# Splitting the source node as 64 x 98 instead of 49 x 128 in a one-hot graph sum

### Which function is being tuned?

```python
def _weighted_mean_agg(ft, w, src, dst, n_nodes):
    m = ft[src] * w[:, None]
    msum = jax.ops.segment_sum(m, dst, num_segments=n_nodes)
    wsum = jax.ops.segment_sum(w, dst, num_segments=n_nodes)
    safe = jnp.where(wsum > 0, wsum, 1.0)
    return jnp.where((wsum > 0)[:, None], msum / safe[:, None], 0.0)

h = jnp.maximum(_layernorm(x, axis=-1), 0.0)
neigh1 = _weighted_mean_agg(h, edge_weight, src, dst, n)
neigh2 = _weighted_mean_agg(h, edge_weight, dst, src, n)   # the sum "back", to the source nodes
x = x + gru(neigh1 @ W1.T, neigh2 @ W2.T, h)
x = x + gcn_twice(x, src, dst)        # layer 2: uses the same lists of edges
# layers 3 and 4 use lists of their own
```

### Which lines change?

The source node is split as 64 parts of 98 nodes. In a cell's product the weights of TensorE are the 128 codes (64 parts x 2 destinations) and the moving matrix has the 98 places, now the one that carries the edges' weights. A product takes 128 partitions x 98 columns, where it took 98 x 128. The tensor in DRAM keeps its size, with rows of 98 numbers instead of 128; its loads keep their shape. The part is found as a shifted product with 2675. The list stage makes both splits: the new one goes to SBUF, the old one to DRAM (`cell_save`), from where the node stage loads it for layer 2.

```diff
+HI = 64
+LOW = -(-BUCKETS * P // HI)
+CODES = GRP * HI
-    turn_save = dram("turn_save", (NBATCH, HALF, KEYS, P), F32)
+    turn_save = dram("turn_save", (NBATCH, HALF, CODES, LOW), F32)
+    cell_save = dram("cell_save", (P, 2, CELLS), BF16)
 # stage_lists, SyncE
+                        for at in range(LG):
+                            sp.wait_ge(taken, at + 1)
+                            sp.dma_start(cell_save[:, :, at * P:(at + 1) * P], next_cell[:, at % 4, :, :]).then_inc(cells_out[at % 4], 16)
 # stage_lists, VectorE, per group of four tiles
-                            v.tensor_copy(key_g, src_i[:, 0, 0:m, :])
-                            v.tensor_copy(low_g, src_i[:, 1, 0:m, :])
+                            both = key[:, b, :, 0:m, :]
+                            v.tensor_copy(key[:, b, 1, 0:m, :], src_i[:, 0, 0:m, :])
+                            v.tensor_copy(low[:, b, 1, 0:m, :], src_i[:, 1, 0:m, :])
                             v.tensor_scalar(here[:, 0, 0:m, :], rel[:, 0:m, :], 0.0, None, ALU.is_equal)
                             then(v.tensor_scalar(here[:, 1, 0:m, :], rel[:, 0:m, :], 1.0, None, ALU.is_equal))
+                            v.tensor_scalar(src_i[:, 0, 0:m, :], e[:, :, 0, :], 2675.0, None, ALU.mult)
                             then(v.tensor_tensor(here[:, 0, 0:m, :], here[:, 0, 0:m, :], here[:, 1, 0:m, :], ALU.add))
-                            then(v.scalar_tensor_tensor(out=key_g, in0=key_g, scalar=1.0, in1=here[:, 0, 0:m, :],
+                            then(v.tensor_scalar(src_i[:, 0, 0:m, :], src_i[:, 0, 0:m, :], 17, 126, ALU.arith_shift_right, ALU.bitwise_and))
+                            then(v.tensor_copy(key_g, src_i[:, 0, 0:m, :]))
+                            then(v.scalar_tensor_tensor(out=low_g, in0=key_g, scalar=-float(LOW // 2), in1=e[:, :, 0, :], op0=ALU.mult, op1=ALU.add))
+                            then(v.scalar_tensor_tensor(out=both, in0=both, scalar=1.0, in1=here[:, 0, 0:m, :].unsqueeze(1).to_broadcast([P, 2, m, P]),
                                                         op0=ALU.add, op1=ALU.mult))
-                            v.scalar_tensor_tensor(out=key_g, in0=here[:, 1, 0:m, :], scalar=1.0, in1=key_g, op0=ALU.mult,
-                                                   op1=ALU.add).then_inc(keys_made, 1)
+                            v.scalar_tensor_tensor(out=both, in0=here[:, 1, 0:m, :].unsqueeze(1).to_broadcast([P, 2, m, P]), scalar=1.0, in1=both,
+                                                   op0=ALU.mult, op1=ALU.add).then_inc(keys_made, 1)
 # stage_lists, TensorE: five transposes a tile instead of three, two tiles in flight instead of four
+                                if at >= 2:
+                                    pe.wait_ge(taken, at - 1 if at < LG else max(at - 3, LG))
 # stage_lists, ScalarE
-                                s.copy(key_tab[:, cols], pt[at % 4][:, 0:P])
-                                s.copy(lo_tab[:, cols], pt[at % 4][:, P:2 * P])
-                                s.copy(w_tab[:, cols], pt[at % 4][:, 2 * P:3 * P]).then_inc(taken, 1)
+                                s.copy(cell_tab[:, :, cols], pt[at % 2][:, 0:2 * P].rearrange("p (k t) -> p k t", k=2))
+                                if at >= 4:
+                                    s.wait_ge(cells_out[at % 4], 16 * (at // 4))
+                                s.copy(next_cell[:, at % 4, :, :], pt[at % 2][:, 2 * P:4 * P].rearrange("p (k t) -> p k t", k=2))
+                                s.copy(w_tab[:, cols], pt[2 + at % 2][:, 0:P]).then_inc(taken, 1)
 # stage_gru_sums, SyncE
-                                         X[0:KEYS, q % XR, :].rearrange("k (c l) -> k c l", c=CQ)).then_inc(stored[q // QT_HALVES], 16)
+                                         X[:, q % XR, :].rearrange("k (c l) -> k c l", c=CQ)).then_inc(stored[q // QT_HALVES], 16)
-            sp.dma_start(AT[h][:, b, :], rows[:, HIS[h].start:HIS[h].stop, :].rearrange("s h l -> s (h l)")).then_inc(turned[h], 16)
+            sp.dma_start(AT[h][:, b, :], rows[:, HIS[h].start * P:HIS[h].stop * P]).then_inc(turned[h], 16)
 # stage_gru_sums, VectorE: per 8 cells
-            v.tensor_tensor(koh[:, b % 2, :, :, :], key_tab ... [P, 2, KEYS, CQ], number, ALU.is_equal)          # bf16
-            v.tensor_tensor(loh[:, b % NOH0, :, :], lo_tab ... [P, CP, P], row, ALU.is_equal)                     # f32
-            v.tensor_tensor(kw[:, b % NOH0, :, :], koh, weights ... [P, 2, CQ, KEYS], ALU.mult)                   # f32
+            v.tensor_tensor(loh[:, b % 2, :, :, :], lo_tab ... [P, 2, LOW, CQ], number, ALU.is_equal)             # bf16
+            v.tensor_tensor(koh[:, b % NOH0, :, :], key_tab ... [P, CP, CODES], row, ALU.is_equal)                # f32
+            v.tensor_tensor(lw[:, b % NOH0, :, :], loh, weights ... [P, 2, CQ, LOW], ALU.mult)                    # f32
 # stage_gru_sums, ScalarE
-                                    s.copy(X[0:KEYS, q % XR, :], ps_cell[q % 2][0:KEYS, :]).then_inc(evacd, 1)
+                                    s.copy(X[:, q % XR, :], ps_cell[q % 2][:, 0:CQ * LOW]).then_inc(evacd, 1)
 # stage_gru_sums, TensorE
-                                last = pe.matmul(ps_cell[q % 2][0:KEYS, r * P:(r + 1) * P], kw[:, b, cell, :], loh[:, b, cell, :], start=True, stop=True)
+                                last = pe.matmul(ps_cell[q % 2][:, r * LOW:(r + 1) * LOW], koh[:, b, cell, :], lw[:, b, cell, :], start=True, stop=True)
 # stage_gru_nodes, SyncE, behind its last load
+                        sp.dma_start(cell_tab[:, :, :], cell_save).then_inc(cells_in, 16)
+                        sp.wait_ge(cells_in, 16)
```

More of the change, by code:

```diff
@@ L209, in invert_std, with stage_lists @@
                                    op0=ALU.mult, op1=ALU.mult).then_inc(scaled, 1)
-        def stage_lists(key_tab, lo_tab, w_tab, rel_tab, dst_tab, first_row):
+        def stage_lists(cell_tab, w_tab, rel_tab, dst_tab, first_row):
             NL = 2 * TK + RK
@@ L245, in stage_lists @@
                 here = sb("l_here", [P, 2, LP, P], F32, ctx)
-                key = sb("l_key", [P, 2, LP, P], F32, ctx)
-                low = sb("l_low", [P, 2, LP, P], F32, ctx)
+                key = sb("l_key", [P, 2, 2, LP, P], F32, ctx)
+                low = sb("l_low", [P, 2, 2, LP, P], F32, ctx)
+                next_cell = sb("l_next_cell", [P, 4, 2, P], BF16, ctx)
                 slots = sb("l_slots", [LG, 2, HALF, GRP], F32, ctx)
@@ L257, in stage_lists @@
                 ps_small = ps("l_ps_small", ctx)
+                cells_out = [sem(f"l_cells_out{b}") for b in range(4)]
                 loaded, x_in, consts, vec = sem("l_loaded"), sem("l_x_in"), sem("l_consts"), sem("l_vec")
@@ L303, in _ @@
                         sp.wait_ge(words_back, 32)
+                        for b in range(4):
+                            sp.wait_ge(cells_out[b], 16 * len(range(b, LG, 4)))
                         sp.wait_ge(first_back, 16)
@@ L426, in _ @@
                             e, b = ends[:, k % RING, 0:m, :, :], k % 2
-                            key_g, low_g = key[:, b, 0:m, :], low[:, b, 0:m, :]
+                            key_g, low_g = key[:, b, 0, 0:m, :], low[:, b, 0, 0:m, :]
                             v.wait_ge(*ends_seen(k))
@@ L433, in _ @@
                                 for j in range(m):
-                                    last = v.tensor_scalar(low[:, b, j, :], e[:, j, 1, :], start[:, LG + g0 + j:LG + g0 + j + 1], None, ALU.subtract)
+                                    last = v.tensor_scalar(low[:, b, 0, j, :], e[:, j, 1, :], start[:, LG + g0 + j:LG + g0 + j + 1], None, ALU.subtract)
                                 last.then_inc(keys_made, 1)
@@ L482, in _ @@
                                 at = before[k] + j
[L483 to L486, removed]
+                                if at >= 2:
+                                    pe.wait_ge(taken, at - 1 if at < LG else max(at - 3, LG))
+                                if which == 0:
+                                    a_bank, w_bank = pt[at % 2], pt[2 + at % 2]
+                                    for kind in range(2):
+                                        pe.transpose(a_bank[:, 2 * kind * P:(2 * kind + 1) * P], key[:, k % 2, kind, j, :], ident[:, :])
+                                        pe.transpose(a_bank[:, (2 * kind + 1) * P:(2 * kind + 2) * P], low[:, k % 2, kind, j, :], ident[:, :])
+                                    pe.transpose(w_bank[:, 0:P], ends[:, k % RING, j, 2, :].bitcast(F32), ident[:, :]).then_inc(turned, 1)
+                                    continue
+                                pe.transpose(pt[at % 4][:, 0:P], key[:, k % 2, 0, j, :], ident[:, :])
+                                pe.transpose(pt[at % 4][:, P:2 * P], low[:, k % 2, 0, j, :], ident[:, :])
                                 pe.transpose(pt[at % 4][:, 2 * P:3 * P], ends[:, k % RING, j, 2, :].bitcast(F32), ident[:, :]).then_inc(turned, 1)
@@ L580, in stage_gru_sums @@
```

(56 more changed lines are left out.)

### What did one profiled run look like?

The page is one execution under the profiler, slowest core; times in us unless marked ns, Lnnn a source line. Parts: engine busy times, 40 slices in busy tenths (PEclk is TensorE's granted clock), DMA queues, the critical chain, the costliest instruction groups (busy, mean ns, idle before and its releaser), DMA issues. The chain is left out here.

```text
span 8946.8 us, 201529 instructions
## 1 busy us (share of the span) xinstructions
PE 7839.2 (88%) x52606; PEld 6264.8 (70%) x52606; DVE 5731.2 (64%) x12613; ACT 4949.7 (55%) x11681; POOL 4899.5 (55%) x5161
## 2 busy tenths in 40 slices
PE   4999999999988999989967777777776888888888
PEld 4999999999966777756655555555555666666665
DVE  6888888888857777621166666666665555555554
ACT  5888888888835444410055555555545444444444
POOL 5777777777710000000037777777762777777774
PEclk8999999999999999999989999999998999999998
DMA  6888888888832222245444455444441222222221
GB/s 187 256 252 256 254 254 251 254 255 253 255 105 87 115 109 114 108 173 189 172 142 138 139 138 138 138 139 139 138 125 50 74 74 74 75 74 75 74 75 53
DMA packets 937412, 1335.34 MB, mean 149 GB/s; under 512 B 174655, under 2 KB 766518, under 8 KB 898132
## 3 DMA queue, kind: packets, MB, share of 16 engines
q1 hardware_dynamic: 745428, 877.05, 30.0%
q0 software_dynamic: 191360, 450.95, 18.5%
HBM read 941.39 MB, written 386.04 MB: 148 GB/s over the span
## 5 line engine op out<-in xcount | busy, mean ns | idle before, releaser
L1865 POOL DMA_INDIRECT x<-table,edge_tab x1632 | 1552.8, 951 | 2372.5 <-POOLq L150 1875.1
L711 POOL DMA_INDIRECT g_G<-table,g_runs x1776 | 1704.1, 960 | 572.2 <-issue 528.9
L2337 POOL DMA_INDIRECT c_G<-table,c_index x1564 | 1480.0, 946 | 479.0 <-issue 451.9
L1950 PE MATMUL p_ps_pre<-own,p_lhs 128*128 x3264 | 863.7, 407 | 487.2 <-issue 305.3
L854 PE MATMUL g_ps_cell<-g_loh,g_kw 128*98 128x128 f32 x9472 | 1191.3, 274 | 31.0 <-DVE g_kw L777 30.7
L1950 PEld LDWEIGHTS p_ps_pre<-own,p_lhs 128*128 128x128 f32 x3264 | 583.2, 194 | 767.0 <-issue 700.9
L854 PEld LDWEIGHTS g_ps_cell<-g_loh,g_kw 128*98 128x98 f32 x9472 | 1094.9, 166 | 35.0 <-DVE g_kw L777 29.4
L1929 ACT ACTIVATE x<-x 128x512 f32<-128x512 f32 x816 | 513.8, 630 | 881.1 <-DVE x L1884 880.8
L869 PE MATMUL g_ps_rev<-g_hrow,g_AT 128*128 (+1 forms) x7252 | 919.6, 276 | 48.7 <-DMA g_AT<-turn_save 44.7
L1884 DVE TENSOR_TENSOR x<-x,p_ps_pre 128x512 f32<-128x512 f32 x816 | 556.6, 682 | 615.8 <-DMA x<-table,edge_tab 599.4
L832 ACT COPY g_X<-g_ps_cell 98x512 f32<-98x512 f32 x1184 | 684.1, 578 | 431.4 <-PE g_ps_cell L854 429.9
(11 more groups left out here) (346 smaller groups left out, 14263.9 us busy)
## 6 DMA issues: line engine op xcount, KB each, us to landing
turn_save<-g_X SPq DMA_DIRECT2D x1184, 196.0 KB
g_AT<-turn_save SPq DMA_DIRECT2D x74, 1600.0 KB
adj_save<-a_A SPq DMA_DIRECT2D x74, 1568.0 KB
a_A<-adj_save SPq DMA_DIRECT2D x74, 1568.0 KB, 6.6
g_AT<-turn_save SPq DMA_DIRECT2D x74, 1536.0 KB
p_rows<-rel_rows SPq DMA_DIRECT2D x408, 96.0 KB
c_ed<-in_edge_dram SPq DMA_DIRECT2D x391, 100.0 KB
g_G<-table,g_runs POOLq DMA_INDIRECT x1776
```

Source lines behind the costliest of these rows:

```text
L711: g.indirect_dma_start(G[:, e % GR, q, 0:D], None, table, bass.IndirectOffsetOnAxis(ap=runs[:, n % 2, 0, RQ * e + q:RQ * e + q + 1], axis= ...
L1865: g.indirect_dma_start(G[:, n % GS * H + q, :], None, table2, bass.IndirectOffsetOnAxis(ap=index[:, H * n + q:H * n + q + 1], axis=0)).the ...
L1950: last = pe.matmul(ps_pre[n % 2][k][:, q % 2 * 2 * D:(q % 2 + 1) * 2 * D], lhs[:, n % LHS, q, :], own[:, bass.ds(bucket[q], 1), :].rearran ...
L2337: g.indirect_dma_start(G[:, s % RS * H + q, :], None, table, bass.IndirectOffsetOnAxis(ap=index[:, H * s + q:H * s + q + 1], axis=0)).then ...
```

### How fast was the old version?

| | |
|---|---|
| time, median of 3 runs | 8943.55 us (8936.54 to 8944.1) |
| profiled execution, its own time | 8948.51 us |
| its span | 8946.8 us |
| mean granted clock of TensorE | 0.972 |
| TensorE busy | 7839.2 us (88%) |
| VectorE busy | 5731.2 us (64%) |
| ScalarE busy | 4949.7 us (55%) |
| GpSimd busy | 4899.5 us (55%) |

### What was predicted before the run?

The prediction took GpSimd's gathers to bound the sums stage. It summed -28 us there, +24 us in the list stage and +4 us for reloading lists to 0 us, forecasting 8951 us, range 8908 to 9045 us.

### Faster or slower?

Run time went up by 6.5%.

The change made the kernel slower: 9514.54 us (median of 8 runs; 9509.14 to 9520.68) against 8936.94 us (8 runs too), a ratio of 1.0645 with a 95% interval of 1.0633 to 1.0656. The profiled execution spans 9516.9 us.

A forecast was written before the change was run, and what follows sets the result against it.

The forecast's parts named there:

- GpSimd near its limit in the sums stage, so that faster products give at most its waits: Sums stage: GpSimd's work sums to 2322 us; the stage can shorten only by its waits, at most 42 us plus some.
- The turned product costs TensorE 86 ns instead of 109: Sums stage, TensorE: cells' products come 86 ns apart instead of about 109, 218 us of TensorE time over 9472 records.
- The sums stage gives back 28 us: Sums stage: 28 us taken off, out of GpSimd's 42 us of waits for ScalarE plus some at the end.
- The list stage costs 24 us: List stage, VectorE: added passes cost 28 us, of which some 4 us fall into its wait for TensorE; 24 us net.
- Loading the old lists again costs 4 us: Behind the node stage: loading the lists again is mostly hidden, estimated at 4 us.
- 31% more packets bring the DMA share to 0.95 and cost 5 to 10 us: Sums stage stores: at an unchanged cost per packet, the DMA share nears 0.95 from 0.82; late rows add 5 to 10 us.
- dear short stores: Sums stage: if short stores cost much more than 512-byte ones, DMA engines become the limit, losing 100 us or more.

### Why was the prediction wrong?

The measured outcome, 6.45% slower, has one main cause: in DRAM the stores' rows of 392 bytes were packed one behind the other, so that, counted from the tensor's start, 15 of 16 begin off the multiples of 128 bytes, and half of all at odd multiples of 8. With the same rows of 392 bytes, the same number of them, each begun at a multiple of 512 bytes in DRAM, the kernel took 8972.56 us instead of 9514.54. (Its loads read zeros of the same size from a small tensor; a kernel that stored packed rows of 384 bytes and loaded what it had stored took 8953.88 us.) The DMA queue of stores and loads kept an engine busy for 20.5 us a batch of 64 cells before the change and for 31.4 us with the packed rows, though it moved the same bytes; with rows at 512-byte steps in DRAM, 301 stores in 600 us and a share of 71.0% give 0.710 x 600 / 18.81 = 22.6 us. With the packed rows the DMA engines were full (share 1.02), staging buffers came free late (ScalarE's copy waited 475.2 us for stores, where it had waited 1.3), the weighing of gathered rows on the same engine came late behind it, and GpSimd waited 619.9 us for it before its gathers, where it had waited 42.0.

Point by point:

- **GpSimd near its limit in the sums stage, so that faster products give at most its waits.** Right, and it held under test: with the stores' rows put back, products with weight and moving matrix both of 98 columns saved some 227 us of TensorE time against 128 weight columns (24 ns on each of 9472 records, an estimate by their distance), and the kernel became 12 us faster, 8939.82 against 8951.48 us.
- **The turned product costs TensorE 86 ns instead of 109.** Wrong. 128 weight columns and 98 moving columns still take 1.03 us for eight records, 109 ns each; with 98 and 98 it is 0.85 us, 85 ns. The 86 ns were read from transposes of 96 columns in the last stage, with 128-wide weights of the same type. But a transpose's weight load isn't that of a product. The kernel before already showed it, 155 ns for one and 200 ns for the other, side by side in its last stage. Those transposes have 96 partitions, but that is not the reason: in the node stage transposes with 128 x 128 weights show 155 ns too, and products 194.

```profile
L2527 PEld LDWEIGHTS f_ps_out<-f_w,f_fm 128*128 128x128 f32 x98 | 14.2, 200 | 4.6 <-issue 0.6
L2518 PEld LDWEIGHTS f_ps_turn<-ident,acc 96*128 96x128 f32 x66 | 7.6, 155 | 6.8 <-issue 6.8
...
L992 PEld LDWEIGHTS u_ps_rz<-u_fm,u_wf 128*128 128x128 f32 x104 | 18.7, 194 | 17.5 <-issue 17.5
...
L981 PEld LDWEIGHTS u_ps_turn<-ident,u_nodes 128*128 128x128 f32 x98 | 12.5, 155 | 8.2 <-issue 6.0 <-DVE u_nodes L1031 2.2
```

  The Trainium skill, TensorE: Matmul & The Clock Gate, section "LDWEIGHTS (loading the stationary operand)", puts a weight load at its number of columns over 1.2, in ns; an estimate by it is 107 ns for 128 and 82 ns for 98. The products' distances agree, 109 and 85 ns; the transposes' 86 ns with 128-wide weights do not.
- **The sums stage gives back 28 us.** Mis-sized. With the stores' rows put back and nothing else, it took 15.3 us less than before (2425.8 against 2441.1 us). GpSimd's wait for ScalarE fell from 42.0 to 11.9 us, but the gathers and the issue between them grew by 13 us together.
- **The list stage costs 24 us.** Near: 27.6 us. The added passes were priced at 28 us, of which 4 were to fall into VectorE's waits. Up to the end of the list stage VectorE was busy for 84.0 us before and 111.4 us after, 27.3 more, so the price was right and none of it fell into waits.
- **Loading the old lists again costs 4 us.** It costs nothing that shows: the node stage's candidates run over 109.5 us in both kernels, and layer 2's first bucket one-hot starts 57.4 us after the last of them in both.
- **31% more packets bring the DMA share to 0.95 and cost 5 to 10 us.** This is the step that failed: it let a packet cost what it had cost, so a row of 392 bytes was priced like one of 512, wherever it lay. The share went to 1.02 while the bytes moved fell from 252 to 205 GB/s, and the sums stage took 545 us more. For the number of packets it was right: with all 128 x 4 rows of each store at 512 bytes the share was 0.93 and the kernel took 8949.07 us. The length cost no time either: with rows of 384 bytes, packed, the kernel took 8953.88 us at a share of 0.88. Of the rows tried only those of 392 bytes packed in DRAM made the packets dear. The prediction named dear short stores as a way to lose 100 us or more, but as a matter of length, with no weight in the sum, and its range ended at 9045 us, about 100 us above the kernel before.

The Trainium skill, DMA: Bandwidth & Descriptors, section "Specifications", asks for at least 512 bytes for full rate and says that below it the engine reads, modifies and writes. The runs here show no such step in the cost at 512 bytes: 128 x 4 rows of 384 bytes kept an engine busy for 21.6 us a batch and the same number of 512 bytes for 23.7 us, both with the DMA share below 1. Its section "How a descriptor splits into AXI transactions" says that a read that doesn't start on a 256-byte boundary begins at the boundary below, and that the bytes in front of it cost beats of 32 bytes. A store reads SBUF, and there the direction agrees: steps of 512 bytes instead of 392 in SBUF alone took 99 us off the sums stage. But 384-byte steps, at most every second of which is on such a boundary, lost nothing in time.

Three things stay open. Which boundary counts in DRAM isn't settled: 384-byte rows begin and end at multiples of 128, and rows at 512-byte steps begin on one and end 8 bytes past a multiple of 64, so it was not tried whether it is the start of a row or that two rows share a piece of memory. Why the engines take longer over such rows isn't shown either. And beginning the rows at 512-byte steps in SBUF alone brought about 100 us (9413.96 us), while the rows stayed packed in DRAM. With rows at 512-byte steps in DRAM little of that is left: the sums stage took 2444.1 us with 392-byte steps in SBUF, some 19 of them in a longer wait for the first list at its start, and 2424.6 us with rows and steps of 512 bytes on both sides.

### What carries over to other kernels?

When a change re-cuts a matrix that is staged through DRAM, look at where each row begins there, not only at bytes and number of packets: pad the row to a round step, or choose a split whose rows come out at one. Here rows at steps of 384 and of 512 bytes were fast and rows packed at 392 were not; other lengths were not tried. Price a product by the wider of its weight and moving matrix, from rows of true products and not of transposes; turning the 98 x 128 product round saved TensorE nothing. And before sizing any gain on the busiest engine, add up the instructions and issue gaps of the other engines: GpSimd's 1.26 us a gather left this stage its 42 us of waits for ScalarE, under 2%, to win, and the stage gained 15 us.

### What did the runs show of the hardware?

- Stores of 128 x 4 rows to DRAM, with the loads on the same queue, kept a DMA engine busy per batch (share of that queue x 600 us / batches) for 23.7 us with 512-byte rows, 21.6 us with packed 384-byte rows, 22.6 us with 392-byte rows at 512-byte steps, and 31.4 us with packed 392-byte rows; with 98 x 4 rows of 512 bytes it was 20.5 us. In the case of 31.4 us the engines were full, and the gathers' unchanged packets took 49% more time a byte too, so some of it is waiting.
- The dear packets moved no more bytes that the profile counts: over the whole program 943.81 MB read from DRAM and 388.47 MB written to it with packed 392-byte rows, and the same with 98 x 4 rows of 512 bytes.
- The place of the rows in SBUF counts too: with packed 392-byte rows in DRAM, steps of 512 instead of 392 bytes in SBUF took the kernel from 9514.54 to 9413.96 us (one run).
- A DMA share of 0.93 at 288 GB/s did no harm to a stage whose gathers and stores run all the time; with the share at 1.02, at 205 GB/s, the stage took 545 us more.
- Float32 products came 109 ns apart with 98 weight and 128 moving columns, 109 ns with 128 and 98, and 85 ns with 98 and 98: the wider side sets the pace. Float32 transposes with 128-wide weights and 96 moving columns came 86 ns apart, and their weight loads show 155 ns where those of products in the same stage show 200.
